# The repair of sums that cross two edge tiles, on 80 rows instead of 79

**Profiler page.** How to read it: one execution, slowest core, us unless ns; L and a number is a source line. 1 busy time by engine, 2 the same in 40 slices (tenths; PEclk the granted TensorE clock), 3 DMA queues, 4 the chain that set the end, 5 groups by cost and what they waited for, 6 DMA issues and landing times. The chain is left out here.

```text
span 4221.7 us, 64469 instructions
## 1 busy us (share of the span) xinstructions
PE 3334.5 (79%) x15056; PEld 2424.8 (57%) x15056; DVE 2765.1 (65%) x6040; ACT 1222.3 (29%) x2877; POOL 2206.5 (52%) x2770
## 2 busy tenths in 40 slices
PE   6999999599995988888563998799401649975799
PEld 4888888455553767776211787688300127741577
DVE  5333333389994899999332898888313648843699
ACT  0111111068884555555110111222100112211222
POOL 1111111476662788887253676566584657755332
PEclk9999999789997999999587999899755879998899
DMA  3333333444442444343275576688301869978698
GB/s 114 118 115 116 118 115 116 143 135 141 142 142 88 130 130 129 129 129 103 72 245 184 167 217 185 205 258 258 94 6 23 264 196 302 308 239 249 226 294 268
DMA packets 384132, 698.27 MB, mean 165 GB/s; under 512 B 93570, under 2 KB 96177, under 8 KB 383922
## 3 DMA queue, kind: packets, MB, share of 16 engines
q1 hardware_dynamic: 313026, 505.52, 36.5%
q0 software_dynamic: 71024, 191.80, 16.2%
HBM read 403.29 MB, written 293.71 MB: 165 GB/s over the span
## 5 line engine op out<-in xcount | busy, mean ns | idle before, releaser
L929 PE MATMUL sums_p_sum<-sums_msg,sums_same 128*128 128x512 f32 x474 | 308.2, 752 | 180.9 <-DMA sums_msg<-x,sums_idx 77.5
L235 PE MATMUL sort_p_out<-sort_w_lo,sort_xT_hi 128*128 128x512 f32 x948 | 370.7, 391 | 0.0
L235 PE MATMUL sort_p_out<-sort_w_hi,sort_xT_hi 128*128 128x512 f32 x948 | 370.5, 391 | 0.0
L429 DVE TENSOR_TENSOR sort_res<-sort_p_out,sort_bias 128x512 f32<-128x512 f32 x158 | 109.3, 692 | 389.9 <-PE sort_p_out L235 389.9
L929 PEld LDWEIGHTS sums_p_sum<-sums_msg,sums_same 128*128 128x128 f32 x474 | 82.8, 215 | 405.5 <-issue 238.3
L532 POOL CAST sort_pos_i<-sort_rank 125x1 int32 (+1 forms) x80 | 17.0, 213 | 570.2 <-DVE sort_rank L418 513.4
L904 DVE COPY sums_res<-sums_p_sum 128x512 f32<-128x512 f32 x237 | 163.3, 689 | 226.6 <-PE sums_p_sum L929 226.3
L235 PE MATMUL sort_p_out<-sort_w_hi,sort_xT_lo 128*128 128x512 f32 x948 | 271.4, 408 | 0.0
L235 PEld LDWEIGHTS sort_p_out<-sort_w_lo,sort_xT_hi 128*128 128x128 f32 x948 | 178.0, 188 | 40.4
L235 PEld LDWEIGHTS sort_p_out<-sort_w_hi,sort_xT_hi 128*128 128x128 f32 x948 | 177.9, 188 | 39.7
L894 ACT CAST sums_same<-all_same 128x128 f32 (+1 forms) x237 | 69.7, 297 | 429.2 <-PE sums_p_sum L929 390.3
(11 more groups left out here) (438 smaller groups left out, 10532.9 us busy)
## 6 DMA issues: line engine op xcount, KB each, us to landing
sums<-sums_res SPq DMA_DIRECT2D x237, 256.0 KB, 4.2
from_src<-sort_res SPq DMA_DIRECT2D x79, 256.0 KB, 2.0
from_dst<-sort_res SPq DMA_DIRECT2D x79, 256.0 KB, 2.6
from_x<-sort_res SPq DMA_DIRECT2D x79, 256.0 KB, 2.0
sums<-messages_res SPq DMA_DIRECT2D x79, 256.0 KB, 2.0
update_fx<-from_x SPq DMA_DIRECT2D x79, 256.0 KB, 2.6
x<-update_res SPq DMA_DIRECT2D x79, 256.0 KB, 4.1
conv_xt<-x SPq DMA_DIRECT2D x79, 256.0 KB, 3.1
```

The lines of the kernel that those rows point to most:

```text
L235: ins = nc.tensor.matmul(out, x_half[:, i, :], w_half[:, j, :], start=n == 0, stop=n == len(products) - 1)
L429: nc.vector.tensor_tensor(res[n][s % 2][:, :], p_out[n][:, :], bias[n][:, :], ALU.add)\
L929: nc.tensor.matmul(p_sum[s][:, :], same[s][:, :], msg[s][:, :], start=True, stop=True)\
```

**Old kernel.**

| what | value |
|---|---|
| median of the timed runs | 4226.2 us |
| lowest and highest timed run | 4225.46 and 4227.6 us |
| span of the profiled execution (the page gives no other time for it) | 4221.7 us |
| busy: PE, DVE, POOL, ACT | 79%, 65%, 52%, 29% |
| DMA, mean over the span | 165 GB/s |
| mean granted TensorE clock | 0.906 |

**Computes.**

```python
msg = local_feats[src]                                  # layer 3; layers 1 and 2 likewise, on other rows
agg = jax.ops.segment_sum(msg, dst, num_segments=n)
...
messages = mish(h @ W2 + b2)                            # layer 0
agg = jax.ops.segment_sum(messages, dst, num_segments=x.shape[0])
...
x = _layernorm(x + _L0_gnn_ref(x, edge_index, edge_attr_64, ...), axis=-1)
x = _layernorm(x + _L1_gnn_ref(x, batch0, edge_index, ...), axis=-1)
x = _layernorm(x + _L2_gnn_ref(x, edge_index, ...), axis=-1)
x = _layernorm(x + _L3_gnn_ref(x, src, dst, 0, ...), axis=-1)
```

**Modification.**

`NJ` is 79 rounded up to a multiple of 16, 80. The repair's load, gather, matmul, add and scatter work on 80 rows. The table of sums has 80 x 128 rows, and the last 128 of them are set to zero before each stage of sums, where one row was set before. The 80 x 80 table `join` and the row list are filled with zeros and with `ZROW` first, once.

```diff
+NJ = -(-NET // 16) * 16
...
+                nc.vector.memset(c["join"][:, :], 0.0).then_inc(blank, 1)
+                nc.vector.memset(c["join_row"][:, :], float(ZROW)).then_inc(blank, 1)
+                dve.wait_ge(blank, 2)
...
-                nc.vector.tensor_tensor(c["join_row"][:, :], in_first[:, :], base_f[:, :], ALU.add).then_inc(join, 1)
+                nc.vector.tensor_tensor(c["join_row"][0:NET, :], in_first[:, :], base_f[:, :], ALU.add).then_inc(join, 1)
...
-                nc.vector.scalar_tensor_tensor(c["join"][:, :], key_all[0:NET, :, 0], key_rows[:, P - 1:P],
+                nc.vector.scalar_tensor_tensor(c["join"][0:NET, 0:NET], key_all[0:NET, :, 0], key_rows[:, P - 1:P],
...
-        zeros = st.sb("zeros", [1, D])
+        zeros = st.sb("zeros", [P, D])
...
-                sp.dma_start(sums[ZROW:ZROW + 1, :], zeros[:, :]).then_inc(zero_row, 16)
+                sp.dma_start(sums[ZROW:, :], zeros[:, :]).then_inc(zero_row, 16)
...
-        tails, joined = st.sb("tails", [NET, D]), st.sb("joined", [NET, D])
+        tails, joined = st.sb("tails", [NJ, D]), st.sb("joined", [NJ, D])
...
-                                                  ap=[[P * D, NET], [1, D]])).then_inc(tails_in, 16)
+                                                  ap=[[P * D, NJ], [1, D]])).then_inc(tails_in, 16)
...
-                nc.tensor.matmul(p_add[0:NET, :], c["join"][:, :], tails[:, :], start=True, stop=True)\
+                nc.tensor.matmul(p_add[0:NJ, :], c["join"][:, :], tails[:, :], start=True, stop=True)\
...
-                nc.vector.tensor_tensor(joined[:, :], joined[:, :], p_add[0:NET, :], ALU.add).then_inc(added, 1)
+                nc.vector.tensor_tensor(joined[:, :], joined[:, :], p_add[0:NJ, :], ALU.add).then_inc(added, 1)
...
-        c["join"], c["join_row"] = sb("join", [NET, NET]), sb("join_row", [NET, 1])
-        c["join_row_i"] = sb("join_row_i", [NET, 1], I32)
+        c["join"], c["join_row"] = sb("join", [NJ, NJ]), sb("join_row", [NJ, 1])
+        c["join_row_i"] = sb("join_row_i", [NJ, 1], I32)
...
-        sums = [dram(f"sums{n}", [ZROW + 1, D]) for n in range(4)]
+        sums = [dram(f"sums{n}", [NJ * P, D]) for n in range(4)]
```

More of the change, by code:

```diff
@@ L559, in list_edges @@
         earlier = st.sb("earlier", [NET, NET])
-        based, join = st.sem("based"), st.sem("join")
+        based, join, blank = st.sem("based"), st.sem("join"), st.sem("blank")
         for halves, _ in weights:
```

**Estimate beforehand.** Transfers were taken to bound the repair, a stage alone between barriers with all its time on the path. Savings of 26 us (front) and 28 us (back) less 2 us for zeros net 52 us: 4226.2 becomes 4174 us, range 4157 to 4195.

**Effect.** Change in run time: -1.5%.

The changed kernel takes 4162.01 us (median of four runs, 4160.73 to 4163.59) against 4225.83 us for the kernel before; the ratio is 0.985, with a 95% interval of 0.9836 to 0.9864. That is 63.8 us less. The profiled execution of the changed kernel took 4162.7 us, with a span of 4161.0 us.

The account below looks back on a forecast made before the run.

Parts of the forecast that it names:

- every microsecond of the repair is on the path: Repair stage, alone between barriers: all its time lies on the path, and transfers bound it.
- few DMA engines carry 79 rows and all carry 80: Repair's transfers: 79 rows seem spread over few DMA engines, row counts that 16 divides over all.
- The front half: Repair, load's issue to add: add starts at about 5.7 us; saves 9.1 us in layer 0, 5.6 in each later; 26 us.
- The back half: Repair, add to next stage: scatter at the gather's 4.8 us plus handover turns 12.5 us into 5.5, four times; 28 us.
- the handover: Repair's back half: 0.7 us added to the scatter's 4.8 us, giving 5.5 us.
- The zero rows: Start of each stage of sums: 256 KB of zeros replace 2 KB; only layer 0's first loads wait; 2 us cost in all.
- The way to the other side: Repair's transfers: spread needs no multiple of 16, they stay slow, extras cost about 3 us: 4229 us; within 0.2% chance 0.06.

**Why the prediction was right, and which terms were small.**

The forecast was 4174 us (4157 to 4195), 52 us less than before; measured were 4162.0 us, 63.8 us less. The mechanism held in the main, and the cause is this: the repair's load, gather and scatter of 79 rows each ran on one DMA engine, and with 80 rows they run on 16. Two prices were too high.

**That every microsecond of the repair is on the path: right.** The repair of the sums that cross two tiles is a stage of its own between barriers, four times in the kernel. The four became 64.3 us shorter by the timelines, and the kernel 63.8 us.

**That few DMA engines carry 79 rows and all carry 80: right, and this is the main cause.** "Few" is one: the packet records of the load have a single end packet with 79 rows and 16 with 80, and its rows run for 7.2 to 10.6 us against 0.9 us; each gather and scatter, whose rows go two by two in packets of 4 KB, has one 2 KB packet for an odd row left over, against 16. The prediction put the rule as a count that 16 divides, which is too narrow. With the repair cut to 75 rows (leaving out the last four tiles), and neither padding nor added zero rows, 15 engines shared each transfer and the kernel took 4160.6 us; with 74 rows two engines did and it took 4190.8 us. In all four counts the number of engines is the largest divisor of the count up to 16. The Trainium skill, DMA: Bandwidth & Descriptors, section "Why a DMA increments its semaphore by 16 and not by 1", states this rule: the largest k up to 16 that divides the slowest dimension of both sides. By that rule 79, 74, 75 and 80 rows give 1, 2, 15 and 16 engines, and the trace agrees, with as many end packets in each load.

**The front half, from the load's issue to the add, 26 us less in the four repairs: mis-sized.** It gave 30.5 us. The gather was priced at 4.8 us, the median of gathers of 256 KB that ran among other transfers, so the add was put at 5.7 us into the repair. In the repair the DMA engines are idle otherwise, and the gather moves 160 KB; its last row was through 3.2 us into the repair, before the matmul's end, and the add started at 4.4 us, behind a load that took 2.3 us to the matmul. In layer 0 the add came 10.4 us earlier, where 9.1 were forecast.

**The back half, from the add to the next stage, 28 us less: mis-sized in the same way, the largest miss.** It gave 33.8 us, 8.4 us per repair where 7.0 were forecast. The scatter landed 2.6 to 2.7 us from its issue, not 4.8; in that time lies its issue on GpSimd, which fell from 1.94 to 0.94 us. Two errors partly cancelled here: the handover from the add to the scatter and from the scatter to the next stage, put at 0.7 us, took 1.4 us in layer 1 (0.27 and 1.11).

**The zero rows, 2 us: seen, but not resolved in the total.** The first load of layer 0's message stage was issued 3.5 us behind the zeros where 128 rows are set to zero, and 2.1 to 2.3 us behind them where one row is. Over the whole stage the difference is lost in the spread: it took 488.8 and 487.8 us in the two kernels with 128 zero rows and 486.6, 486.7 and 488.5 us in the three with one. The kernel with 75 rows and one zero row took 4160.6 us and the changed one 4162.0; their runs overlap.

**The way to the other side, that the spread does not depend on the count: did not happen.** With the load alone put back to 79 rows the kernel took 4185.8 us, 23.8 us more than with all three transfers on 80 rows.

**What to carry to other kernels.**

Look at the row count of every transfer that something waits for. Where its largest divisor up to 16 is small, pad it, or cut it where the work allows, to a count with a good one; the rule is shown here for four counts of rows of 2 KB. Where several transfers run side by side ahead of one wait, do it for all of them: with the load alone on 79 rows, 23.8 of the 63.8 us were lost again. A transfer of 158 KB that takes longer than one of 256 KB in the same trace is a sign. For the price after the change look for a transfer of the same size under the same load: the median of 4.8 us, of 256 KB in a busy stage, was nearly twice the 2.6 us that 160 KB took in an idle moment. How much of this the size made and how much the other transfers was not separated.

**What the runs showed of the hardware beyond that.**

An indirect transfer on one engine is also slow to issue. GpSimd's issue of the gather took 1.93 us with 79 rows, 1.37 us with 74, 0.95 us with 75 and 0.92 us with 80, in the order of the 8-byte packets that go with it (585, 252, 2 and 0). That these packets are what takes the time was not tested. These numbers fit packets that fill up the engines without rows: 585 is 15 x 39 and 252 is 14 x 18, where one engine's 79 rows go as 39 packets of 4 KB and one of 2 KB. What those packets are for was not tried.

Two transfers on one engine each can meet on the same one. In layer 0 the load of 79 rows needed 12.2 us to its matmul beside a gather of 79 rows, and 9.2 us beside one of 80 rows that was spread; in the other three layers it took 8.7 to 9.0 us beside the gather of 79. The packet records do not name the engine, but their times show the meeting. In layer 0, from 6.2 us after the load's issue until the load's last row at 11.5 us, packets of the two take turns: one of the gather's 4 KB, about 160 ns, then one of the load's 2 KB, 84 ns, each starting as the one before ends, within 4 ns. In layers 1 to 3 the packets of the two run at the same time.
